# First-stage second layers with token rows as output, and an earlier normalisation chain

### What is the reference?

```python
def cond(x):     # 8 experts 128->512->128, two of them per batch with weights w, and a shared one
    out = sum(w[b, e] * (gelu(x @ g[e]) * (x @ u[e])) @ d[e])
    return out + (gelu(x @ sg) * (x @ su)) @ sd
def ffn(c):      # c = cond(x)
    h = (c - mean(c)) / sqrt(var(c) + 1e-5) * gamma + beta
    probs = softmax(h @ router_w.T); top = argmax(probs)
    routed = silu(h @ q(w1[top]).T) @ q(w2[top]).T * probs[top]   # q: ternary weights
    return silu(h @ q(sw1).T) @ q(sw2).T + routed
return x + ffn(cond(x))
```

### What was edited?

`down` and `down_shared` exchange the operands: the activations are the stationary operand, the weights move. A piece of `down` becomes twelve matmuls of 128 columns, a piece of `down_shared` four instead of two, and `ps_out` holds tokens by features. `to_tokens` and its semaphore are gone; `statistics` and `normalise` read `c_sb`, which is twice as long. `second_weights` uses `ps_a` instead of `ps_b`.

```diff
-    TOKENS_AT = [(1, 4), (2, 3), (3, 3)]
-    NORM_AT = [(1, 6), (2, 5), (3, 5)]
-    FEATURES_AT = [(1, 7), (2, 6), (3, 6)]
-    LOGITS_AT = [(2, 0), (2, 7), (3, 7)]
+    STATISTICS_AT = [(1, 3), (2, 2), (3, 2), (3, 7)]
+    NORM_AT = [(1, 7), (2, 4), (3, 4)]
+    FEATURES_AT = [(2, 0), (2, 5), (3, 5)]
+    LOGITS_AT = [(2, 1), (2, 6), (3, 6)]
...
-                    pe.matmul(dst, w16[:, w_cols(e, 0, col)], hi, start=first and m == 0, stop=False)
-                    pe.matmul(dst, w16[:, w_cols(e, 0, col)], lo, start=False, stop=False)
-                    last = pe.matmul(dst, w16[:, w_cols(e, 1, col)], hi, start=False, stop=final and m == 1)
+                for t in range(NJ):
+                    dst = ps_out[batch % 2][:, t * P:(t + 1) * P]
+                    for m in range(2):
...
+                        pe.matmul(dst, hi, w16[:, w_cols(e, 0, col)], start=first and t == m == 0, stop=False)
+                        pe.matmul(dst, hi, w16[:, w_cols(e, 1, col)], start=False, stop=False)
+                        last = pe.matmul(dst, lo, w16[:, w_cols(e, 0, col)], start=False, stop=final and t == m == 1)
...
-                if (i, q) == (3, 0):
+                if (i, q) == (2, 7):
                     ranks(0)
...
-                if u == TU[0]:
-                    to_tokens(4)
-                if u == TU[2]:
-                    experts_of(1)
...
                 if u > TU[0]:
                     second_layer(u - 1)
+                if u == TU[2]:
+                    experts_of(1)
...
-            seconds = [(0, 3), (0, 5), (0, 7), (1, 1), (1, 3), (1, 6), (2, 1), (2, 5)]
+            seconds = [(0, 3), (0, 5), (0, 7), (1, 1), (1, 4), (1, 7), (2, 3), (2, 5)]
...
-                if (i, q) == (2, 2):
+                if (i, q) == (2, 4):
                     split(0)
-                if (i, q) == (3, 0):
+                if (i, q) == (2, 7):
                     sort(0)
...
-                if f == 5:
+                if f == 4:
                     deviation(0)
-                if f == 7:
+                if f == 6:
                     deviation(1)
```

More of the change, by code:

```diff
@@ L457, in down_shared @@
                 pe.wait_ge(prod_done, Q + 1)
[L458 to L461, removed]
+                for t in range(NJ):
+                    for m in range(2):
+                        last = pe.matmul(ps_out[batch % 2][:, t * P:(t + 1) * P],
+                                         a32[:, Q % 4, m * S + t * P:m * S + (t + 1) * P],
+                                         sd_32[Q % 2][:, m * P:(m + 1) * P], start=first and t == m == 0,
+                                         stop=not first and t == m == 1)
                 last.then_inc(down_done, 1)
@@ L468, in down @@
                 pe.wait_ge(alo_done, Q - SHQ + 1)
[L469 to L472, removed]
[L473 to L475 removed]
+                for t in range(NJ):
+                    dst = ps_out[batch % 2][:, t * P:(t + 1) * P]
+                    for m in range(2):
+                        col = 2 * I + (2 * (Q % 2) + m) * P
+                        hi, lo = (a16[:, Q % 4, part, m * S + t * P:m * S + (t + 1) * P] for part in range(2))
+                        pe.matmul(dst, hi, w16[:, w_cols(e, 0, col)], start=first and t == m == 0, stop=False)
+                        pe.matmul(dst, hi, w16[:, w_cols(e, 1, col)], start=False, stop=False)
+                        last = pe.matmul(dst, lo, w16[:, w_cols(e, 0, col)], start=False, stop=final and t == m == 1)
                 last.then_inc(down_done, 1)
@@ L485, in x_transpose @@
                 last.then_inc(xt_done, 1)
[L487 to L494, removed]
             def to_features(part, bank_free, count):
@@ L772, in normalise @@
                 act.wait_ge(rstd_done, part + 1)
-                for t, cols in part_cols(part):
-                    last = act.activation(norm[:, t, :], ps_a[:, cols], ACT.Identity,
+                for t, _ in part_cols(part):
+                    last = act.activation(norm[:, t, :], c_tile(t), ACT.Identity,
                                           bias=shift[:, t % NT:t % NT + 1], scale=rstd[:, t % NT:t % NT + 1])
@@ L801, in _ @@
                 if (i, q) == (1, 2):
-                    second_weights(0, ps_b)
+                    second_weights(0, ps_a)
                 if (i, q) == (2, 2):
-                    second_weights(1, ps_b)
+                    second_weights(1, ps_a)
                 if (i, q) == (2, 4):
-                    second_weights(2, ps_b)
+                    second_weights(2, ps_a)
                 if (i, q) == (3, 2):
-                    second_weights(3, ps_b)
+                    second_weights(3, ps_a)
                 if (i, q) == (3, 4):
-                    second_weights(4, ps_b)
+                    second_weights(4, ps_a)
                 if (i, q) in NORM_AT:
@@ L958, in take_batch @@
                 dve.wait_ge(down_done, SHQ + 4 * b + 4)
-                if b % 2 == 0 and n >= 1:
-                    dve.wait_ge(t1_done, n)
-                dve.scalar_tensor_tensor(out=c_sb[:, (b % 2) * S:(b % 2 + 1) * S], in0=ps_out[b % 2][:, 0:S],
+                if n >= 2:
+                    dve.wait_ge(norm_done, n - 1)
+                dve.scalar_tensor_tensor(out=c_sb[:, b % 4 * S:(b % 4 + 1) * S], in0=ps_out[b % 2][:, 0:S],
                                          scalar=1.0 / (WS * WS), in1=shared[:, b * S:(b + 1) * S],
@@ L967, in statistics @@
                 cols = slice(first % NT, first % NT + tiles)
-                dve.wait_ge(t1_done, part + 1)
-                for t, at in part_cols(part):
-                    last = dve.bn_stats(stats[:, t % NT, :], ps_a[:, at])
+                dve.wait_ge(out_taken, B + (first + tiles) // NJ)
+                for t, _ in part_cols(part):
+                    last = dve.bn_stats(stats[:, t % NT, :], c_tile(t))
                 last.then_inc(stats_done, 1)
```

26 lines of the change are left out of this document (11 added, 15 removed).

### Where does the old version spend its time?

How to read it: one execution, slowest core, us unless ns; L and a number is a source line. 1 busy time by engine, 2 the same in 40 slices (tenths; PEclk the granted TensorE clock), 3 DMA queues, 4 the chain that set the end, 5 groups by cost and what they waited for, 6 DMA issues and landing times.

```text
span 201.6 us, 4484 instructions
## 1 busy us (share of the span) xinstructions
PE 169.7 (84%) x1375; PEld 144.9 (72%) x1375; DVE 136.8 (68%) x350; ACT 114.6 (57%) x281; POOL 86.3 (43%) x139
## 2 busy tenths in 40 slices
PE   0699799999999996799999999779755999379680
PEld 0377588888888995588888887458644999269580
DVE  0348999973799999547998986686761345721655
ACT  4329666465776863827794655755448387326330
POOL 5080000004999599244799477100750004724600
PEclk9999999999999999559999999999996699969998
DMA  3997669995000000000000001250126123313413
GB/s 110 304 338 244 184 190 298 302 340 153 16 13 18 13 7 18 7 13 5 7 10 13 16 26 54 69 142 0 42 63 197 37 72 107 93 39 91 129 45 104
DMA packets 26823, 19.80 MB, mean 98 GB/s; under 512 B 4713, under 2 KB 23537, under 8 KB 26801
## 3 DMA queue, kind: packets, MB, share of 16 engines
q1 hardware_dynamic: 25616, 17.38, 29.3%
q0 software_dynamic: 896, 1.84, 3.0%
q10 hardware_dynamic: 288, 0.30, 0.6%
HBM read 13.28 MB, written 5.64 MB: 94 GB/s over the span
## 4 chain that ended last, share of the span: by engine, by line
PE 57%; DVE 11%; issue 8%; ACT 7%; another core or an unknown queue 4%; SPq 4%; POOL 4%; DMA 3%; DVEq 0%; ACTq 0%; POOLq 0%
PE ps_gate L664 7%; PE ps_out L459 6%; PE ps_up L664 5%; PE ps_gate L446 3%; PE ps_up L446 3%; PE ps_gate L448 3%; PE ps_gate L447 3%; PE ps_up L447 3%; PE ps_up L448 3%; DMA region<-in_L_cond_skill_down 3%; DVE a L912 2%; PE ps_out L473 2%; PE ps_out L475 2%; PE ps_out L474 2%
## 5 line engine op out<-in xcount | busy, mean ns | idle before, releaser
L728 ACT ACTIVATE g_sb<-ps_gate 128x512 f32<-128x512 f32 x48 | 28.6, 595 | 30.4 <-PE ps_gate L448 26.6
L906 DVE SCALAR_TENSOR_TENSOR a_sb<-g_sb,mix_w,ps_up 128x512 f32<-128x512 f32 x32 | 23.9, 746 | 15.3 <-PE ps_up L448 9.4
L446 PE MATMUL ps_up<-x,w 128*128 128x256 f16 x96 | 26.9, 280 | 2.1 <-DVE a L906 1.5
L446 PE MATMUL ps_gate<-x,w 128*128 128x256 f16 x96 | 27.3, 285 | 1.6 <-DVE x L882 1.4
L447 PE MATMUL ps_gate<-x,w 128*128 128x256 f16 x96 | 27.3, 285 | 0.0
L448 PE MATMUL ps_gate<-x,w 128*128 128x256 f16 x96 | 27.2, 284 | 0.0
L447 PE MATMUL ps_up<-x,w 128*128 128x256 f16 x96 | 26.8, 280 | 0.0
L448 PE MATMUL ps_up<-x,w 128*128 128x256 f16 x96 | 26.8, 279 | 0.0
L1295 POOL DMA_INDIRECT routed<-routed_scratch,slot_u x14 | 13.3, 952 | 28.1 <-DMA routed_scratch<-w 24.4
L876 DVE SCALAR_TENSOR_TENSOR w<-region,w 128x512 f16<-128x512 f32 x26 | 17.4, 681 | 8.4 <-ACT w L712 6.0
L734 ACT ACTIVATE a<-a_sb 128x512 f16<-128x512 f32 x32 | 20.1, 627 | 4.4 <-DVE a_sb L906 4.4
(11 more groups left out here) (150 smaller groups left out, 388.6 us busy)
## 6 DMA issues: line engine op xcount, KB each, us to landing
region<-in_L_cond_skill_gate SPq DMA_DIRECT2D x8, 256.0 KB, 4.1
region<-in_L_cond_skill_up SPq DMA_DIRECT2D x8, 256.0 KB, 4.5
region<-in_L_cond_skill_down SPq DMA_DIRECT2D x8, 256.0 KB, 5.2
x_tok<-in_x SPq DMA_DIRECT2D x4, 256.0 KB, 6.3
f_raw<-in_L_ffn_expert_w SPq DMA_DIRECT2D x1, 1024.0 KB, 11.3
routed_scratch<-w SPq DMA_DIRECT2D x4, 256.0 KB, 2.6
sorted_scratch<-zeros SPq DMA_DIRECT2D x1, 960.0 KB, 10.6
sorted_scratch<-zeros SPq DMA_DIRECT2D x1, 832.0 KB, 11.2
```

The source lines that it names most:

```text
L446: pe.matmul(dst, w16[:, w_cols(e, 0, col)], x16[:, 0, xs], start=True, stop=False)
L728: act.activation(g_sb[:, Q % 2, :], ps_gate[Q % 2][:, :], ACT.Gelu_apprx_tanh, scale=1.0 / WS).then_inc(gelu_done, 1)
L906: dve.scalar_tensor_tensor(out=dst, in0=g_sb[:, Q % 2, :], scalar=weight, in1=ps_up[Q % 2][:, :], op0=ALU.mult, op1=ALU.mult).then_inc(pro ...
```

### What were the times without the change?

| | |
|---|---|
| median of 3 runs | 201.23 us (200.9 to 202.34) |
| the profiled execution, its own time | 203.34 us |
| its span, first to last instruction | 201.6 us |
| busy: PE, DVE, ACT, POOL | 84%, 68%, 57%, 43% |

### Faster or slower?

The kernel now needs 2.7% less time.

The changed kernel takes 195.98 us (median of 4 runs, 195.79 to 197.26); the ratio to the kernel before, on one chip, is 0.9727 (95% interval 0.9676 to 0.9778), and the median of the kernel before, with one run more than the three of the forecast, is 201.78. The forecast was 194.8, with a range of 190.8 to 200.5. The profiled execution takes 195.82, of it 194.1 span, against 203.34 and 201.6.

What follows compares the result with a forecast made beforehand. PE was taken as the bound, its first features held up by a late POOL round, with half clock behind. Terms +0.9, -1.3, -1.25, -4.6, +1.3, -1.5 sum to -6.45, taking the median from 201.23 to 194.8 us; range 190.8 to 200.5.

Steps and rivals of the forecast that it cites:

- Operands exchanged: PE's second-layer matmuls: 32 pieces of `down` add 0.5 and 16 of `down_shared` 0.4, together +0.9 us.
- uncovered weight loads: Rival on PE: weight loads of the exchanged matmuls are not covered and each takes twice its 0.056; 230 us, chance 0.03.
- Transposes: PE's transposes to tokens in the loop, four per block at 0.43, go for three blocks: -1.3 us.
- First block's wait: PE's wait ahead of the first features shrinks from 2.95 to 1.6 to 1.7, ACT's list being late next: -1.25 us.
- Clock: The 9.21 us behind that wait, at clock 0.50, take 4.6 at full clock if 1.7 idle leaves it up: -4.6.
- New waits: Blocks 1 and 2 come one step sooner: 0.9 ahead of `ranks`, 0.4 at block 2's features, together +1.3 us.
- Second stage: Second register load of tile experts moves behind a second layer that covers it, 1.2, plus 0.3 of last transposes: -1.5 us.
- the clock falls again: Rival: the clock also falls behind the 1.7 us of idle time left, losing the 4.6; 199.4 us, chance 0.27.
- POOL becomes late: Rival: block 2's normalisation waits at (3, 4) behind POOL's rounds and scatters, PE waits 5; 204.4 us, chance 0.10.

Runs made afterwards that it cites:

- e1: Changed kernel with all five tables of times put back, keeping exchanged operands, missing transposes and later register load: 199.11 us, ratio 0.9889 to the kernel before.
- e6: Changed kernel with the absolute sums of expert 6 moved on ACT from (1, 7) to (1, 5): 194.76 us, ratio 0.9640 to the kernel before.
- e3: Changed kernel with the first block's times alone put back: 200.05 us, ratio 0.9976 to the kernel before.
- e5: Changed kernel with ranks and sort of the first group put back from (2, 7) to (3, 0): 195.87 us, ratio 0.9699 to the kernel before.
- e8: e6 with the deviation of block 1 also put back on POOL behind round 7: 196.28 us, ratio 0.9728 to the kernel before.
- e4: Changed kernel with the second register load of tile experts put back ahead of the second layer: 195.96 us, ratio 0.9693 to the kernel before.
- c1: The changed kernel itself, unaltered, run once more beside other kernels on one chip: 195.89 us, ratio 0.9713 to the kernel before.
- e2: Kernel before with the first block's times alone changed, old operands and transposes kept: 200.04 us, in a second run 198.31, ratio 0.9837.
- e7: Changed kernel with the absolute sums of expert 7 moved from (2, 1) to (1, 7), ahead of the first normalisation: 197.94 us, ratio 0.9779 to the kernel before.
- e9: Changed kernel with the first group's eight indirect scatter DMAs replaced by plain ones, leaving out its sorting: 195.28 us, ratio 0.9668 to the kernel before.

### Why was the prediction nearly right?

The side and the range held, and in the profiled executions the mechanism was the one that I named. Without the fall of the clock, as e1 shows, the gain has another source, which the sum does not hold (under the clock below), and that the median came so near is in part luck. The sum was -6.45 against the profiled execution; between the profiled executions it is -7.52, between the medians -5.3 (201.23 to 195.98; -5.8 from 201.78) and -5.5 by the ratio. Term by term:

- **Operands exchanged, +0.9: right.** `down` costs 0.67, or 0.0558 for each of twelve, as against 0.056 forecast, `down_shared` 0.89 against 0.895. From the gelu of (0, 0) to that of (1, 1) lie 17.94 before and 18.12 after, 0.02 for each of nine pieces; with 0.02 for each shared piece all 48 make 1.0. The rival of uncovered weight loads is dead. The floor of 62 ns for instructions decoded by software, of which the Trainium skill speaks (TensorE: Matmul & The Clock Gate, section "Wait — 56ns, not 53.3ns?"), does not bind here: the rows show 55.8.
- **Transposes, -1.3: right where it can be seen alone.** From (1, 1) to (1, 6) 10.70 became 10.33, with 0.1 for five dearer pieces in it: 0.47 for the first block against 0.43.
- **First block's wait, -1.25: right place, a little small.** I expected 1.6 to 1.7 to be left and ACT's normalisation to end at 82.3. It ended at 82.88, but PE came later than I worked out: it had waited 0.42 ahead of the `down` of that step and reached the features at 82.01. What was left is 0.93 + 0.42 = 1.35, so -1.6. That ACT's own list would be late next, with the absolute sums in it, was right, and e6 removes that.
- **Clock, -4.6: right for the profiled execution, too large for the median.** A fall costs 4.25 up to (2, 4) by the comparison with e1. But e1 and e3 show that after the same 3.10 the clock falls in one execution and not in another. I read one profiled execution and took its fall for a property of the kernel. The trap was in sight: that execution lay 2.1 above the median, and I carried its difference over whole. The other profiled execution that fell there, e3's, lies 2.5 above its median too (202.54 against 200.05). The two executions of the kernel before with the highest clocks (0.972 and 0.971) took 199.02 and 199.33, still 3 above the changed kernel. At like mean clocks the kernels lie some 4 apart: five executions of the kernel before at 0.963 to 0.966 took 200.45 to 201.11, four of the changed kernel at 0.964 to 0.968 took 195.39 to 197.95. So the wait costs something without the fall, as in e1 (199.11); how often the fall comes was not counted.

  Nor does the 4.25 last. e1 is 4.15 ahead of the kernel before at (2, 4), but 2.70 at (3, 7). The windows from the gelu of (1, 6) to that of (3, 7), of the kernel before, e1 and the changed kernel, columns as in the earlier trace rows:

```profile
76.26:127.13 50.87, 47.35 (x388) 40.02 (x387) 39.01 (x103) 30.07 (x72) 33.26 (x45) 0.90 0.07 18
...
76.40:124.43 48.03, 41.99 (x481) 37.41 (x479) 39.12 (x104) 30.36 (x73) 32.44 (x45) 1.00 0.08 19
...
76.36:121.52 45.16, 41.62 (x475) 37.09 (x474) 38.23 (x94) 30.39 (x72) 33.57 (x48) 1.00 0.08 20
```

  PE is idle for 3.52, 6.04 and 3.54 of them (length less busy time): with the old times and the clock up it waits again further on. So the change takes the low clock off an execution that has it, and 2.5 of waits off one that does not. My sum has the moved times without the clock at nothing (-1.25 + 1.3); from e1 to the changed kernel, both at full clock there, they bring (3, 7) forward by 2.9.
- **New waits, +1.3: the places right, the sum a little more.** Ranks 0.97 (0.9 forecast), block 2's features 0.52 (0.4), block 1's 0.24, together 1.7. Whether they are a loss is not shown apart: e3, with the first block late and blocks 1 and 2 sooner, has a ratio of 0.9976 where e1, without the sooner blocks, has 0.9889, but the intervals overlap. The mechanism that I gave for block 2 was wrong, though: POOL was not late. The statistics on DVE were, by the third deviation's wait of 1.18 for them, and by e5 and e8, since DVE has become the second limit.
- **Second stage, -1.5: not settled.** I gave the register load 1.2. By e4's time nothing of that can be measured, though in its profiled execution the load did hold PE up for 1.40; in c1 the rows come nearly as late as a load would end. From the gelu of (3, 7) to the end, spans last 74.5 before and 72.6 after, 1.9 of the 7.5. The four profiles with the load ahead of the layer (before, e2 twice, e4) have 73.3 to 76.8 there, the ten with the load behind it 71.5 to 75.4: they lean the way of the forecast, but overlap. The clock alone does not explain it, as e1 takes 72.0 at a clock of 0.91 in this stretch and the kernel before 74.5 at 0.92.

Of the rivals, "the clock falls again" did not happen behind the first block's wait in the profiles of the changed kernel, of c1 or even of e7. It is not refuted for good: in e8 the clock fell to 0.50 behind 1.96 of idle time, little more than the 1.7 of the forecast. "POOL becomes late" did not happen either, as all of POOL's work moved forward with the first stage.

One row of the Trainium skill fits: VectorE: DVE Perf Modes, section "The TRN2 errata", charges ScalarE more for reading SBUF than PSUM, 0.17 for four by my estimate from that page. The four normalisations took 81.25 to 82.79, 1.54, where those from PSUM took 1.38.

### What carries over to other kernels?

A chain that an early engine holds up by a step pays twice where TensorE's clock falls behind the gap, but how often it falls is not in one trace: before a clock term goes into a sum, compare the profiled execution with the median of the runs, and ask which waits come back once the clock stays up. Where a copy or a transpose stands between two engines, exchanging the matmul's operands can be worth more than the transposes: here it took a wait of 1.47 between engines (e2) out of the chain that was set sooner. Once the gap is closed, ask which engine is second: here it was DVE, and moves on POOL or PE that did not relieve it gained nothing (e5, e8).

### What was not expected of the hardware?

Signals from PE came late while POOL's indirect DMAs ran. In the changed kernel the last matmul for the gate of (3, 6) starts at 117.14 and lasts 0.27, but the gelu that waits for nothing else starts at 119.71; with plain DMAs of the same bytes it starts at 117.21, and that last matmul had started at 116.90. DVE's product of that step had waited 2.93, and waits for nothing with plain DMAs. The same shows during the second group's scatters and the gathers (3.88 at 165.52). Whether the indirect addresses or the many small writes do it was not tried apart. Nor is it excluded that any DMA of POOL would do it at that moment: in e9 the last plain one was issued by 116.08, ahead of this signal, while the indirect ones went on to 120.45.

The clock can differ behind equal idle time: 1.00 behind 3.10 in e1, 0.50 behind 3.10 in e3 and behind 2.95 before; 1.00 behind 2.07 in e7, 0.50 behind 1.96 in e8; 1.00 behind 0.93 in the changed kernel.
